# Attention matmuls reordered on TensorE, tile 0's output ahead of tile 1's carried state, and unit 7's upper split moved to GpSimd

## What was changed

Four things are moved; no computation is added or dropped.

- On TensorE the idle matmul (which opens bank 1) and the centre matmul stood between the values and the scores. Both now stand behind the transposes of the keys, centre first.
- On TensorE `output(0)` stands between `attended(1)` and the two `carried(1)`, and `output(1)` follows them; the wait on the constant `mean` moves behind both.
- On VectorE `unscaled(0)` stands ahead of `divide(1)`.
- GpSimd makes the upper part of unit 7 too, and ScalarE's splits of units 8, 9 and 10 each stand one place earlier.

The weight units are queued by the same loop as before, all behind one another, and the diff does not touch it.

```diff
@@ -40,7 +40,7 @@
 FUTURE = -1.0e30
 
 NARROW = 2
-POOL_UPPER = (2, 3, 4, 5, 6)
+POOL_UPPER = (2, 3, 4, 5, 6, 7)
 EARLY = 8
 W_SLOTS, H_SLOTS, SIL_SLOTS, U_BANKS = 8, 12, 4, 3
 LAST = UNITS - 1
@@ -352,13 +352,12 @@
 
             silu(0)
             silu(1)
-            split(7)
+            split(8)
             silu(2)
-            split(8)
+            split(9)
             silu(3)
-            split(9)
+            split(10)
             silu(4)
-            split(10)
             silu(5)
             silu(6)
             act.wait_ge(s_rtt, 1)
@@ -458,8 +457,8 @@
                 V.tensor_tensor(x1l[:, own], x1t[:, own], x1h[:, own].bitcast(f32), ALU.subtract).then_inc(s_x1l, 1)
 
             divide(0)
+            unscaled(0)
             divide(1)
-            unscaled(0)
             unscaled(1)
             normalise(0)
             normalise(1)
@@ -615,14 +614,7 @@
             for c in range(CHUNKS):
                 last = mm(vdb[:, E * c:E * c + E], xd[:, c].rearrange("p n k -> p (n k)"), wv, start=True, stop=True, skip_group_check=True)
             last.then_inc(s_vd_p, 1)
-            pe.wait_ge(s_idle, 1)
-            pe.wait_ge(s_fq, 1)
-            mm(bank[:, 1, :].rearrange("p (k c) -> p k c", k=4), idle[:, :],
-               idle[:, :].unsqueeze(1).to_broadcast([P, 4, P]), start=True, stop=False, skip_group_check=True)
             pe.wait_ge(s_fk, 1)
-            pe.wait_ge(s_made, MADE["centre"])
-            mm(kwb[:, 0:P], wo, centre[:, :], start=True, stop=True, skip_group_check=True)
-
             pe.wait_ge(s_qxv, 1)
             pe.wait_ge(s_qxa, 2)
             pe.wait_ge(s_qxp, 1)
@@ -646,8 +638,13 @@
             last.then_inc(s_st, 1)
             pe.wait_ge(s_fkd, 1)
             for c in range(CHUNKS - 1):
-                last = transpose(kwb[:, P + P * c:2 * P + P * c], fkd[:, c].rearrange("p n k -> p (n k)"), ident[:, :])
-            last.then_inc(s_kt, 1)
+                transpose(kwb[:, P + P * c:2 * P + P * c], fkd[:, c].rearrange("p n k -> p (n k)"), ident[:, :])
+            pe.wait_ge(s_made, MADE["centre"])
+            mm(kwb[:, 0:P], wo, centre[:, :], start=True, stop=True, skip_group_check=True).then_inc(s_kt, 1)
+            pe.wait_ge(s_idle, 1)
+            pe.wait_ge(s_fq, 1)
+            mm(bank[:, 1, :].rearrange("p (k c) -> p k c", k=4), idle[:, :],
+               idle[:, :].unsqueeze(1).to_broadcast([P, 4, P]), start=True, stop=False, skip_group_check=True)
 
             def attended(t):
                 for c in (2 * t, 2 * t + 1):
@@ -694,11 +691,11 @@
             pe.wait_ge(s_att_a, 2)
             pe.wait_ge(s_att_v, 2)
             attended(1)
+            output(0)
             carried(1, sma[:, 1, :], 0)
             carried(1, sma[:, 2, :], 1).then_inc(s_num, 1)
+            output(1)
             pe.wait_ge(s_set, SET["mean"])
-            output(0)
-            output(1)
 
             def narrow(u, t, part, tokens):
```

## What the kernel has to compute

```python
B, L, E, H, D, CHUNK = 4, 512, 128, 16, 8, 32
# attention: q = (elu(x Wq) + 1) * D**-0.5,  k = elu(x Wk) + 1,  v = x Wv
def step(carry, inp):                      # causal linear attention, chunk by chunk
    S, Z = carry
    qi, ki, vi = inp
    attn = jnp.einsum('bhld,bhmd->bhlm', qi, ki) * causal
    num = jnp.einsum('bhlm,bhme->bhle', attn, vi) + jnp.einsum('bhld,bhde->bhle', qi, S)
    den = attn.sum(-1) + jnp.einsum('bhld,bhd->bhl', qi, Z)
    ...
    return ((S, Z), (num, den))
out = num / jnp.maximum(den, 1e-06)        # then out @ W_out.T
x = _layernorm(x + attention(x))
# mixture of experts: 64 routed experts of inner width 88, top 8 of 64 out of 4 of 8 groups, 2 shared
rw = _route(x, gate_w, gate_bias)          # (tokens, 64), zero where not chosen
expert_out = jax.vmap(lambda g, u, d: _mlp(x, g, u, d))(Wg, Wu, Wd)   # silu(x g.T) * (x u.T) @ d.T
routed = jnp.einsum('eth,te->th', expert_out, rw)
shared = _mlp(x, Sg, Su, Sd)
x = _layernorm(x + routed + shared)
```

## Baseline

| | before |
|---|---|
| time, median of 2 runs | 88.25 us (87.66 to 88.84) |
| the profiled execution's own time | 88.2 us |
| its span on the slowest core (core 0) | 86.2 us |
| spans of all cores | 77.9 to 86.2 us |
| granted TensorE clock, cores 0, 1, 4, 5 | 0.832 to 0.835 |
| granted TensorE clock, cores 2, 3, 6, 7 | 0.990 to 1.000 |
| busy on core 0: TensorE, VectorE, ScalarE, GpSimd | 94%, 57%, 40%, 41% of the span |
| chain that ended last, by engine | PE 85%, DVE 6%, ACT 3%, issue 2% |

### Its profile

How to read it: one execution, slowest core, us unless ns; L and a number is a source line. 1 busy time by engine, 2 the same in 40 slices (tenths; PEclk the granted TensorE clock), 3 DMA queues, 4 the chain that set the end, 5 groups by cost and what they waited for, 6 DMA issues and landing times.

```text
span 86.2 us, 2065 instructions; the slowest of 8 cores (77.9 to 86.2 us)
## 1 busy us (share of the span) xinstructions
PE 80.6 (94%) x676; PEld 76.4 (89%) x676; DVE 48.8 (57%) x121; ACT 34.5 (40%) x67; POOL 35.6 (41%) x45
## 2 busy tenths in 40 slices
PE   4999989899999999999999999999999999999920
PEld 1379877699999999999999999999999999999910
DVE  3428962316898979999641605654456544463070
ACT  5019470059787427605051342355422222208040
POOL 4906539999149902950532505533455000000000
PEclk9999988888888888888888888888888888888886
DMA  0979989989999999100000000000000000000002
GB/s 7 248 82 337 278 254 325 319 265 322 342 325 319 312 326 377 64 8 0 0 0 0 0 8 4 0 0 0 0 0 0 0 8 0 0 0 0 0 0 61
DMA packets 4041, 9.88 MB, mean 115 GB/s; under 512 B 448, under 2 KB 832, under 8 KB 4032
## 3 DMA queue, kind: packets, MB, share of 16 engines
q1 hardware_dynamic: 3888, 9.70, 36.7%
q10 hardware_dynamic: 144, 0.07, 0.3%
HBM read 9.64 MB, written 0.13 MB: 113 GB/s over the span
## 4 chain that ended last, share of the span: by engine, by line
PE 85%; DVE 6%; ACT 3%; issue 2%; DVEq 0%; ACTq 0%
PE bank L772 28%; PE bank L741 13%; PE bank L742 13%; PE bank L745 13%; PE bank L708 5%; PE bank L597 2%; PE bank L601 2%; PE bank L661 2%; PE bank L685 1%; ACT qx L297 1%; PE bank L606 1%; PE bank L677 1%; DVE cum L418 1%; PE bank L656 1%; ACT lnf L374 1%
## 5 line engine op out<-in xcount | busy, mean ns | idle before, releaser
L276 POOL TENSOR_TENSOR wl<-raw,wh 128x512 fp32r<-128x512 f32 x21 | 26.7, 1281 | 25.0 <-ACT wh L345 24.3
L741 PE MATMUL bank<-x1h,wh 128*128 128x256 f32 x84 | 27.1, 323 | 0.0
L772 PE MATMUL bank<-raw,hid 128*128 128x128 f32 x184 | 27.1, 307 | 0.0
L351 ACT ACTIVATE sil<-bank 128x512 f32<-128x512 f32 x23 | 13.7, 597 | 32.0 <-PE bank L745 32.0
L772 PEld LDWEIGHTS bank<-raw,hid 128*128 128x128 f32 x184 | 25.8, 223 | 0.0
L745 PE MATMUL bank<-x1l,wh 128*128 128x256 f32 x84 | 25.5, 303 | 0.0
L742 PE MATMUL bank<-x1h,wl 128*128 128x256 f32 x84 | 25.5, 303 | 0.0
L475 DVE TENSOR_TENSOR bank<-bank,sil 128x512 f32<-128x512 f32 x14 | 9.8, 699 | 16.1 <-PE bank L745 16.1
L741 PEld LDWEIGHTS bank<-x1h,wh 128*128 128x128 f32 x84 | 18.5, 220 | 0.2 <-issue 0.2
L742 PEld LDWEIGHTS bank<-x1h,wl 128*128 128x128 f32 x84 | 18.5, 220 | 0.0
L745 PEld LDWEIGHTS bank<-x1l,wh 128*128 128x128 f32 x84 | 18.4, 219 | 0.0
(11 more groups left out here) (128 smaller groups left out, 75.2 us busy)
## 6 DMA issues: line engine op xcount, KB each, us to landing
raw<-w_units SPq DMA_DIRECT2D x23, 384.0 KB, 12.8
in_a<-a_in SPq DMA_DIRECT2D x1, 259.0 KB, 2.9
in_b<-b_in SPq DMA_DIRECT2D x1, 256.0 KB, 3.2
in_router<-router_in SPq DMA_DIRECT2D x1, 64.0 KB, 2.9
out<-yo SPq DMA_DIRECT2D x1, 64.0 KB, 1.5
out<-yo ACTq DMA_DIRECT2D x1, 64.0 KB, 1.6
```

Of the source, the lines that this page charges most:

```text
L276: G.tensor_tensor(wl[:, u % W_SLOTS, :], raw[:, u, 0:GU], wh[:, u % W_SLOTS, :].bitcast(f32), ALU.subtract).then_inc(s_wl, 1)
L351: S.activation(sil[:, u % SIL_SLOTS, :], gbank(u), ACT.Silu).then_inc(s_sil, 1)
L741: mm(own, big, x1h[:, :], start=True, stop=False, skip_group_check=True)
L772: last = mm(outb[t], slot(u)[:, OWN * c + P * t:OWN * c + P * t + P], raw[:, u, GU + P * c:GU + P * c + P], start=False, stop=stop and c = ...
```

## A guess before measuring

The prediction took TensorE to bound the kernel where the change acts and almost everywhere behind it. Its sum was 88.25 + 0.27 (output 1 later) - 0.1 (denominator earlier), about 88.4 us, range 87.4 to 89.4.

## Timing with the edit

New time over old: 0.918, so faster.

| | before | after |
|---|---|---|
| median of all timed executions | 87.64 us (87.52 to 88.84, 10) | 80.81 us (80.43 to 81.22, 11) |
| ratio after to before, 95% interval | | 0.918 (0.9126 to 0.9235) |
| span of the slowest core in the profiled execution | 86.2 us | 79.3 us |
| spans of all cores | 77.9 to 86.2 us | 78.2 to 79.3 us |
| granted TensorE clock by core | 0.83 on 0, 1, 4, 5; 0.99 to 1.00 on the rest | 0.99 to 1.00 on all |

The kernel became 8.2% faster, where 88.4 us was forecast. The cores that ran at full clock before took 77.9 to 79.6 us; after, all eight take 78.2 to 79.3 us. So the work as such did not get shorter. In the profiled execution four cores stopped losing a fifth of their clock. Twelve executions of the kernel after have their clocks on record (the median takes eleven; the twelfth took 81.28 us), and the lowest mean clock of a core in them is 0.987.

The account below looks back on a forecast made before the run.

Parts of the forecast that it names:

- the granted clock of 0.81 in the long stretch: TensorE on the slowest core, 36 to 82 us: taken as busy all 46.00 us at a granted clock of 0.81.
- only idle time of TensorE ahead of 23 us: TensorE's opening: with no matmul added or dropped, only its idle time ahead of 23 us can be won or lost.
- any gain over 2%: Whole kernel: faster by over 2%, chance 0.08.
- The denominator: Denominator matmul, waiting for VectorE's prod behind the scan: comes at most 0.1 us earlier.
- The output projection of tile 1: TensorE's second stretch: output 0 ahead of carried delays tile 1's numerators and output 1; loses about 0.27 us.
- GpSimd's extra unit (7): GpSimd's idle 2.95 us before 24.92: unit 7 fits, frees ScalarE early, moves nothing where TensorE has no gap.
- The scores: TensorE's opening: scores come about 0.5 us earlier, as the idle and centre matmuls now stand behind them.

## Review

### Why the prediction was wrong: the clock was taken as given

**The main cause of the outcome.** On four of eight cores of the kernel before the granted clock of TensorE fell from 1.00 to 0.81 near 10 us and stayed there to its last matmul, and those cores took 85.5 to 86.2 us against 77.9 to 79.6 us of the others. With the change no core fell in 12 of 12 executions. What the change does for that is one thing: two small matmuls (idle and centre) no longer stand ahead of the scores. With these two put back and the rest of the change kept, five of six executions had cores with a mean clock of 0.83 and the median was 88.15 us. With only these two moved and the rest left as before, one of ten did and the median was 81.26 us; beside these, 13 of 19 executions of the kernel before did (median 87.55 us).

**The step that failed.** The prediction took the granted clock of 0.81 in the long stretch as given. From TensorE being busy there and no matmul being dropped it concluded that only idle time of TensorE ahead of 23 us could be won or lost, and so its sum has no term for the clock. The same 24 us at full clock hold 211 matmul instructions in place of 182. The spans of 77.9 us at full clock and of 86.2 us at 0.81 from one and the same program were at hand, and it was not asked what the four slow cores had done before their clock fell. The gap between the two groups, 6 to 8 us, was the largest prize in the profile; the chance of any gain over 2% was put at 0.08. The range of 87.4 to 89.4 us held only executions at the old clock.

**Why the place of two matmuls matters.** Without them TensorE stood still ahead of the scores, waiting for GpSimd's scaled queries: for 0.60 us on four cores of the profiled execution, 0.30 us on two and about 0.14 us on two. A kernel that moved no matmul and only waited there (0.40 to 0.74 us on each core) was never throttled in ten executions, that is, no core had a mean clock under 0.90, and it took 81.66 us, where 13 of 19 executions of the kernel before in the same series were throttled. A kernel with the two matmuls in both places, so that the pause was filled, was throttled in two of four. So in this series a pause ahead of the scores was enough to keep the clock; that the later place does nothing rests on few executions. How the pause does it is not shown. It need not be long on every core: with the change each of the four pairs of cores had one with 0.60 us and one with 0.14 to 0.30 us, and none fell. In the profiled execution of the kernel before, cores 2 and 6 kept their clock with no such pause. The wait also delays the scores, and no run parts the delay from the idle time. Whether a pause a little earlier, or right behind the scores, protects as well stays open: in the series in which these ran, no execution of the kernel before was throttled either.

**The rule that bears on it.** The Trainium skill, page "TensorE: Matmul & The Clock Gate", section "Seeing it yourself", describes a peak-current limiter that sets the clock to 13/16 (81.2%) of 2.4 GHz when three cores of a die run dense matmuls, and holds it while the load lasts. The 0.81 agrees. The rest does not: the page has it take the whole die, and here it took two cores of each die, in other executions a single pair. By that rule this kernel would run at 0.81 on all eight cores before and after the change, and the kernel after runs some 50 us of dense matmuls on eight cores at 0.99 to 1.00. The measurement decides: the long stream by itself does not bring the fall here, and what stands in the opening of the kernel changes its odds. That it is current was not tested.

**What held.** The denominator did not come earlier: from the scores' start to it is 2.93 us before and 2.92 us after on a core at full clock. The output projection of tile 1 was forecast to come 0.27 us later; the stretch from the denominator to the first token matmul grew by 0.33 us (5.55 to 5.88 us), and the wait for that projection from 0.34 to 0.62 us on that core. Of GpSimd's extra unit (7) no effect can be made out: with it and the order of the outputs left as before, the kernel took 81.26 us, but no run undid it alone. At equal clock the kernel is about as fast as before: executions of the kernel before that kept their clock took 79.79 to 81.76 us, those of the kernel after 80.43 to 81.28 us.

**What missed beside it.** The scores were forecast 0.5 us earlier. On a core at full clock whose values start early they did not move: from the values' start to the scores' it is 1.64 us before (6.34 to 7.98) and 1.66 us after (6.14 to 7.80). GpSimd's share of the queries comes last, at 7.84 us before and 7.65 us after, and the two matmuls had only hidden that wait. On cores whose values start at 7.25 us or later it is 1.42 to 1.43 us before and 1.19 to 1.36 us after, so about 0.2 us earlier at most.

### What to carry to other kernels

When cores that run the same program show two granted clocks, price the gap between them first, find the microsecond at which the clock falls, and ask of a change what it does ahead of that, even if it only opens or closes a pause. Count the executions with a fallen clock, with the other kernel taking turns on the same chip: one kernel was throttled in 13 of 19 executions in one series, in none of 19 in a later one on the same chip, and in none of 7 on another chip, so a ratio of medians also holds the odds of that hour. And a busy TensorE says nothing of its pace: 182 and 211 instructions both read as 24.00 us of 24.00.

### What the runs showed of the hardware

- **The clock is lost by pairs of cores.** In 49 executions on one chip (19 of the kernel before, 30 of four others) a pair (0 and 1, 2 and 3, 4 and 5, 6 and 7) fell 33 times, and never one core of it without the other. In 11 of the 21 executions with a fall it was one pair alone, and the other pair of its die kept 0.98 or more.
- **In the traces it falls early or not at all.** In the two profiled executions with a fall it came between 9.7 and 11.4 us of the core's span, 1.7 to 2.7 us after the scores began, and lasted to the last matmul. No profiled core that was at 1.00 at 12 us fell to 0.81 in the long dense stretch. Two executions without a trace, one of the kernel before and one with only the two matmuls moved, had a pair with a mean clock of 0.857 to 0.883, where the cores of the traces that fell have 0.828 to 0.837: those pairs ran longer at the higher clock, and whether their clock fell later or came back is not known.
- **It depends on more than the kernel.** The same kernel was throttled in 13 of 19 executions of one series, in 0 of 19 of a later one on the same chip, and in 0 of 7 on another chip. What differed between the first two was not found.
- **Two pauses in a row can cost more than their length.** With TensorE waiting 1.05 us behind the scores, and then 1.30 us for VectorE, all within 4 us, the granted clock of one core was 0.50 (1.2 GHz) for about three microseconds; with 1.05 and 0.28 to 0.71 us on the seven others it stayed at 1.00. That kernel took 83.69 us where the kernel before took 81.25 us. The Trainium skill, page "TensorE: Matmul & The Clock Gate", section "What's actually happening", says that the slow level is the default and activity releases it; these rows agree. One pause of 0.60 us left the clock at 1.00.
